# Edge stage: turns joined pair by pair, and scores put together from lifts, two masks and predicated copies

## The diff under test

The four turns are no longer walled off from each other: when a pair ends its last iteration, its outputs are combined and its next turn's first iteration begins, while the other pair is still in its scores (`across`, on each engine). The inputs of the first projection are read from `xT` itself instead of from the slot's copy.

The scores are put together in another way. ScalarE lifts all four types. GpSimd masks types 1 and 2, adds them, and adds the value that marks missing edges (now divided by ALPHA and put in ahead of the leaky maximum). VectorE copies type 4 over type 3 where the mask of type 4 is set, and that over GpSimd's sum where the type is at least 3 (`copy_predicated`). The scaling of the probabilities goes from VectorE to GpSimd. ScalarE keeps a slot's values ahead of the other slot's exponential, and VectorE takes the columns of the next scores between the two slots' chains.

```diff
+                def combine(i, pair):
+                    for s in pair:
                         pe.wait_ge(xctx_ok, turn(i, s))
                         for b in range(EB):
                             out = PS[:, Y[s], b * D:(b + 1) * D]
@@ -341,6 +328,39 @@
                             mm = pe.matmul(out, xctxT[s][:, b * S:(b + 1) * S], w_cbT[:, 1, :], start=False, stop=True)
                         mm.then_inc(combined_raw, 1)
...
+                def start(i, pair):
+                    for s in pair:
+                        pe.matmul(PS[:, X[s], 0:ET], w_plT[:, :], xT[:, bass.ds((i * NS + s) * ET, ET)], start=True, stop=True).then_inc(pl_raw, 1)
...
+                def iterations(i):
+                    with pe.Fori(1, T_ITER) as t:
+                        for pair in (EARLY, LATE):
+                            tail(i, t - 1, pair)
+                            head(i, t, pair)
...
+                with pe.Fori(0, TURNS - 1) as i:
+                    iterations(i)
+                    for pair in (EARLY, LATE):
+                        tail(i, T_ITER - 1, pair)
+                        combine(i, pair)
+                        start(i + 1, pair)
+                        for s in pair:
+                            pe.wait_ge(group_done, turn(i, s))
+                            pe.wait_ge(x_ok, turn(i + 1, s))
+                            pe.wait_ge(pl_ok, turn(i + 1, s))
+                        head(i + 1, 0, pair)
+                iterations(TURNS - 1)
+                for pair in (EARLY, LATE):
+                    tail(TURNS - 1, T_ITER - 1, pair)
+                    combine(TURNS - 1, pair)
...
-                def lift(i, t, s):
-
+                def lift(i, t, s, two):
                     act.wait_ge(c_raw, round_(i, t, s))
-                    for b in range(EB):
-                        for m in range(2):
-                            ins = act.activation(lifted[s][:, b, m, :], PS[:, X[s], (b * 2 + m) * S:(b * 2 + m + 1) * S],
+                    for m in (2 * two, 2 * two + 1):
+                        for b in range(EB):
+                            ins = act.activation(lifted[s][:, m, b, :], PS[:, (X, Y)[two][s], (b * 2 + m % 2) * S:(b * 2 + m % 2 + 1) * S],
...
+                def context(i, s):
+                    act.wait_ge(mu_raw, round_(i, T_ITER - 1, s))
+                    act.activation(xctxT[s][:, :], PS[:, X[s], ET:2 * ET], ACT.Identity, bias=b_mu).then_inc(xctx_ok, 1)
+
+                def take_x(i, s):
+                    act.activation(xg[s][:, :], xT[:, bass.ds((i * NS + s) * ET, ET)], ACT.Copy).then_inc(x_ok, 1)
+
+                def lifts(i, t_scores, scores, i_other, t, other):
+                    lift(i, t_scores, scores[0], 0)
+                    for s in other:
+                        keep_probT(i_other, t - 1, s)
+                    lift(i, t_scores, scores[0], 1)
+                    for two in range(2):
+                        lift(i, t_scores, scores[1], two)
+
                 def beside(i, t_scores, scores, t, other):
-
-                    for s in scores[:1]:
-                        lift(i, t_scores, s)
-                    for s in other:
-                        keep_probT(i, t - 1, s)
-                    for s in scores[1:]:
-                        lift(i, t_scores, s)
+                    lifts(i, t_scores, scores, i, t, other)
                     for s in other:
                         set_columns(i, t, s)
                     for s, o in zip(scores, other):
+                        keep_v(i, t, o)
                         exp(i, t_scores, s)
-                        keep_v(i, t, o)
...
+                with act.Fori(0, TURNS - 1) as i:
+                    iterations(i)
+                    across(i, T_ITER - 1, LATE, i, EARLY)
+                    across(i + 1, 0, EARLY, i, LATE)
...
-                def add_up(i, t, pair):
-
-                    for s in pair:
-                        pool.wait_ge(types_ok, types(i, s))
-                        pool.wait_ge(lifted_ok, round_(i, t, s))
-                        pool.tensor_tensor(scored[s][:, :, 0:2, :], lifted[s][:, :, :, :], is_type[s][:, :, 0:2, :], ALU.mult)\
-                            .then_inc(early_ok, 1)
-                        pool.wait_ge(early_ok, round_(i, t, s))
-                        pool.wait_ge(late_ok, round_(i, t, s))
-                        pool.tensor_tensor(half[s][:, :, :, :], scored[s][:, :, 0:2, :], scored[s][:, :, 2:4, :], ALU.add).then_inc(half_ok, 1)
+                def base(i, t, s):
+                    pool.wait_ge(types_ok, types(i, s))
+                    pool.wait_ge(lifted_ok, 2 * round_(i, t, s) - 1)
+                    pool.tensor_tensor(lifted[s][:, 0:2, :, :], lifted[s][:, 0:2, :, :], is_type[s][:, 0:2, :, :], ALU.mult).then_inc(masked_ok, 1)
+                    pool.wait_ge(masked_ok, round_(i, t, s))
+                    pool.tensor_tensor(lifted[s][:, 0, :, :], lifted[s][:, 0, :, :], lifted[s][:, 1, :, :], ALU.add).then_inc(summed_ok, 1)
+                    pool.wait_ge(summed_ok, round_(i, t, s))
+                    pool.tensor_tensor(edge[s][:, :, :], lifted[s][:, 0, :, :], no_edge[s][:, :, :], ALU.add).then_inc(base_ok, 1)
+
+                def to_prob(i, t, s):
+                    pool.wait_ge(inv_ok, round_(i, t, s))
+                    pool.tensor_tensor(prob[s][:, :, :], prob[s][:, :, :],
+                                       inv_sum[s][:, :].unsqueeze(2).to_broadcast([S, EB, S]), ALU.mult).then_inc(prob_ok, 1)
 
                 with pool.Fori(0, TURNS) as i:
-                    add_up(i, 0, EARLY)
-                    with pool.Fori(1, T_ITER) as t:
-                        add_up(i, t - 1, LATE)
-                        add_up(i, t, EARLY)
-                    add_up(i, T_ITER - 1, LATE)
+                    with pool.Fori(0, T_ITER) as t:
+                        for pair in (EARLY, LATE):
+                            for s in pair:
+                                base(i, t, s)
+                            for s in pair:
+                                to_prob(i, t, s)
...
                     for m in range(TYPES):
-                        dve.tensor_scalar(is_type[s][:, :, m, :], adj[:, groups, :], float(m + 1), None, ALU.is_equal).then_inc(types_ok, 1)
-                    dve.tensor_scalar(no_edge[s][:, :, :], adj[:, groups, :], 0.0, NO_EDGE, ALU.is_le, ALU.mult).then_inc(types_ok, 1)
+                        dve.tensor_scalar(is_type[s][:, m, :, :], adj[:, groups, :], float(m + 1), None, ALU.is_ge if m == 2 else ALU.is_equal)\
+                            .then_inc(types_ok, 1)
+                    dve.tensor_scalar(no_edge[s][:, :, :], adj[:, groups, :], 0.0, NO_EDGE / ALPHA, ALU.is_le, ALU.mult).then_inc(types_ok, 1)
...
-                def late_types(i, t, s):
-
+                def pick(into, s, m):
+                    dve.sem_inc(lift_seen, 1)
+                    dve.copy_predicated(into, is_type[s][:, m, :, :].bitcast(i32), lifted[s][:, m, :, :]).then_inc(picked_ok, 1)
+
+                def pick_last(i, t, s):
                     dve.wait_ge(types_ok, types(i, s))
-                    dve.wait_ge(ac_ok, round_(i, t, s))
-                    dve.wait_ge(c_raw, round_(i, t, s))
-                    for b in range(EB):
-                        for m in (2, 3):
-                            ins = dve.scalar_tensor_tensor(
-                                out=scored[s][:, b, m, :], in0=PS[:, Y[s], (b * 2 + m - 2) * S:(b * 2 + m - 1) * S],
-                                scalar=ac[s][:, b, m:m + 1], in1=is_type[s][:, b, m, :], op0=ALU.add, op1=ALU.mult)
-                    ins.then_inc(late_ok, 1)
-
-                def to_max(i, t, s):
-                    dve.wait_ge(half_ok, round_(i, t, s))
-                    dve.tensor_tensor(edge[s][:, :, :], half[s][:, :, 0, :], half[s][:, :, 1, :], ALU.add).then_inc(edge_ok, 1)
-                    dve.wait_ge(edge_ok, round_(i, t, s))
+                    dve.wait_ge(lifted_ok, 2 * round_(i, t, s))
+                    pick(lifted[s][:, 2, :, :], s, 3)
+
+                def pick_both(i, t, s):
+                    dve.wait_ge(base_ok, round_(i, t, s))
+                    dve.wait_ge(picked_ok, 2 * round_(i, t, s) - 1)
+                    pick(edge[s][:, :, :], s, 2)
+
+                def relu(i, t, s):
+                    dve.wait_ge(picked_ok, 2 * round_(i, t, s))
                     dve.scalar_tensor_tensor(out=logit[s][:, :, :], in0=edge[s][:, :, :], scalar=ALPHA, in1=edge[s][:, :, :],
                                              op0=ALU.mult, op1=ALU.max).then_inc(relu_ok, 1)
+
+                def to_max(i, t, s):
                     dve.wait_ge(relu_ok, round_(i, t, s))
-                    dve.tensor_tensor(logit[s][:, :, :], logit[s][:, :, :], no_edge[s][:, :, :], ALU.add).then_inc(open_ok, 1)
-                    dve.wait_ge(open_ok, round_(i, t, s))
```

(199 more changed lines are left out.)

34 lines of the change are left out of this document (6 added, 28 removed).

## The program it belongs to

```python
for t in range(T_ITER):                       # 4 iterations
    cmd = _lin(q_base, w_qt[t], b_qt[t])
    xc = x_ctx * var_drop
    pl = _lin(x_loc, w_pl, b_pl)
    pc = _lin(xc, w_pc, b_pc)
    x_joint = jnp.concatenate([x_loc, xc, pl * pc], axis=-1)
    q = _lin(x_joint, w_q, b_q)
    k = _lin(x_joint, w_k, b_k) * _lin(cmd, w_pk, b_pk)[:, None, :]
    v = _lin(x_joint, w_v, b_v) * _lin(cmd, w_pv, b_pv)[:, None, :]
    edge_score = jnp.zeros(adj.shape, jnp.float32)
    for i in range(n_types):                  # types 1 to 4 count
        if types >> i & 1 == 1:
            w1, w2 = (wes[i - 1, :d], wes[i - 1, d:])
            s = (q @ w1)[:, :, None] + (k @ w2)[:, None, :]
            edge_score = edge_score + jnp.where(adj == i, s, 0.0)
    e = jnp.where(edge_score > 0, edge_score, ALPHA * edge_score)
    logits = jnp.where(adj_pos, e, jnp.float32(-9000000000000000.0))
    prob = jax.nn.softmax(logits, axis=-1)
    message = jnp.einsum('bij,bjd->bid', prob, v)
    x_ctx = _lin(jnp.concatenate([xc, message], axis=-1), w_mu, b_mu)
return _lin(jnp.concatenate([x_loc, x_ctx], axis=-1), w_cb, b_cb)
```

## Baseline

| | |
|---|---|
| time, median of 3 runs | 1708.26 us (1704.08 to 1710.77) |
| profiled execution: time, span | 1708.65 us, 1706.9 us |
| PE busy over the span | 1345.7 us (79%) |
| DVE busy | 1196.3 us (70%) |
| ACT busy | 757.4 us (44%) |
| POOL busy | 639.6 us (37%) |
| 200 to 280 us, inside the edge stage: PE, DVE, ACT, POOL busy | 59.90, 62.09, 30.90, 27.36 of 80 us |
| GpSimd's masks, line 428, 128x512 | x64, 1271 ns each, 300.9 us idle before them, ended by ScalarE's lifts |
| GpSimd's adds, line 432, 128x512 | x64, 1334 ns each |

### Its profile

How to read it: one execution, slowest core, us unless ns; L and a number is a source line. 1 busy time by engine, 2 the same in 40 slices (tenths; PEclk the granted TensorE clock), 3 DMA queues, 4 the chain that set the end, 5 groups by cost and what they waited for, 6 DMA issues and landing times. The chain is left out here.

```text
span 1706.9 us, 32998 instructions
## 1 busy us (share of the span) xinstructions
PE 1345.7 (79%) x10056; PEld 968.6 (57%) x10056; DVE 1196.3 (70%) x3112; ACT 757.4 (44%) x2595; POOL 639.6 (37%) x873
## 2 busy tenths in 40 slices
PE   4786877877857889999985566659999996884995
PEld 3665656666635556666664444335555555763774
DVE  3787777868846678888873677658888884443554
ACT  1443443443417577778773233423333322331441
POOL 0442433424321112122211355645454522665663
PEclk9998999999979899999998677779999997897998
DMA  5000000000059992000000133441211103112334
GB/s 183 1 0 0 0 0 0 0 0 0 0 130 202 201 198 49 0 0 0 0 0 15 52 108 108 144 132 50 73 50 57 66 26 102 40 40 68 83 87 157
DMA packets 135914, 103.34 MB, mean 61 GB/s; under 512 B 26630, under 2 KB 126986, under 8 KB 133538
## 3 DMA queue, kind: packets, MB, share of 16 engines
q1 hardware_dynamic: 131298, 93.98, 22.6%
q0 software_dynamic: 4544, 8.47, 1.5%
HBM read 43.63 MB, written 59.70 MB: 61 GB/s over the span
## 5 line engine op out<-in xcount | busy, mean ns | idle before, releaser
L428 POOL TENSOR_TENSOR scored<-lifted,is_type 128x512 f32<-128x512 f32 x64 | 81.4, 1271 | 300.9 <-ACT lifted L362 300.9
L939 ACT ACTIVATE weight<-PS,head_nmax 128x128 f32<-128x128 f32 x512 | 144.8, 384 | 17.4 <-DVE head_nmax L1072 17.3
L1819 PE MATMUL PS<-x3T,diag 128*128 128x256 f32 x512 | 142.2, 401 | 0.6 <-DVE x3T L1940 0.5
L1877 ACT ACTIVATE diag<-ident,decay 128x128 f32<-128x128 f32 x256 | 86.3, 393 | 95.3 <-PE PS L1819 77.1
L369 ACT ACTIVATE prob<-logit,neg_max 128x128 f32<-128x128 f32 x128 | 50.0, 393 | 174.7 <-DVE neg_max L482 174.7
L1933 DVE SCALAR_TENSOR_TENSOR grown<-x3T,decay_now,PS 128x256 f32<-128x256 f32 x256 | 111.7, 477 | 17.8 <-PE PS L1808 3.4
L303 PE MATMUL PS<-ident,ac 128*128 128x128 f32 x512 | 72.6, 293 | 58.3 <-ACT v_tok L354 58.3
L1940 DVE TENSOR_SCALAR x3T<-PS 128x512 f32<-128x512 f32 x128 | 88.4, 691 | 17.7 <-PE PS L1819 11.7
L1072 DVE TENSOR_REDUCE head_nmax<-PS 128x4 f32<-128x512 f32 x128 | 85.3, 679 | 21.3 <-PE PS L800 21.3
L1819 PEld LDWEIGHTS PS<-x3T,diag 128*128 128x128 f32 x512 | 89.7, 195 | 17.7 <-ACT diag L1877 1.4
L303 PEld LDWEIGHTS PS<-ident,ac 128*128 128x128 f32 x512 | 60.5, 148 | 68.5 <-DVE ac L458 63.2
(11 more groups left out here) (343 smaller groups left out, 3727.8 us busy)
## 6 DMA issues: line engine op xcount, KB each, us to landing
rows_d<-no_row SPq DMA_DIRECT2D x7, 3640.0 KB, 43.1
x_part<-xn_d SPq DMA_DIRECT2D x16, 1024.0 KB, 4.6
xn_d<-xn_high SPq DMA_DIRECT2D x32, 256.0 KB, 2.7
xn_d<-xn_low SPq DMA_DIRECT2D x32, 256.0 KB, 2.9
xnT<-rows_d SPq DMA_DIRECT2D x78, 65.0 KB, 1.9
gateT<-y_d SPq DMA_DIRECT2D x16, 256.0 KB, 5.7
rows_d<-no_row SPq DMA_DIRECT2D x1, 3705.0 KB, 43.2
xT<-in_xT SPq DMA_DIRECT2D x1, 2048.0 KB, 8.8
```

Of the source, the lines that this page charges most:

```text
L428: pool.tensor_tensor(scored[s][:, :, 0:2, :], lifted[s][:, :, :, :], is_type[s][:, :, 0:2, :], ALU.mult)\
L939: ins = act.activation(weight[s][:, n, :], PS[:, 4 + 2 * s + r % 2, j * S:(j + 1) * S], ACT.Exp, bias=head_nmax[s][:, n:n + 1])
L1819: mm = pe.matmul(PS[:, bank(j, g), (g % 2) * DI:(g % 2 + 1) * DI], diag[:, j % DIAGS, g, :], state[(j - 1) % RING][:, g, :], start=False, ...
L1877: ins = act.activation(diag[:, j % DIAGS, g, :], ident[:, :], ACT.Copy, scale=decay[:, g, bass.ds(c * STEPS + j, 1)])
```

## Timing with the edit

New time over old: 0.9722, so faster.

| | before | after |
|---|---|---|
| time, median | 1708.74 us (1704.08 to 1710.77) | 1658.08 us (1656.2 to 1660.59) |
| ratio of the times, 95% interval | | 0.9722 (0.9706 to 0.9738) |
| span of the profiled execution | 1706.9 us | 1654.4 us |
| edge stage, first copy of inputs to last output | 34.1 to 487.4 us | 34.7 to 452.7 us |
| attention stage, to its last line 1106 (after: 1190) | to 918.6 us | to 868.8 us |

The kernel is 2.8% faster. Of the 52.5 us between the two profiled spans, the edge stage gave 34.7. But the attention stage, whose code is the same, took 431.2 us before and 416.1 us after: it gave 15.1. The rest gave 2.7.

What follows compares the result with a forecast made beforehand. No engine is full; TensorE's chain from probabilities to score transposes, with VectorE's and ScalarE's answers, sets the half round. 8 x 11.1 + 13 = 102 us a turn saves 35 us in three, plus 3 to 5: 1669 us, within 1645 to 1692.

Steps and rivals of the forecast that it cites:

- A turn falls to 102 us: Edge stage: eight halves of 11.1 us plus 13 us for crossings make 102 us a turn, 11.5 us under before.
- The half round: Inside an edge-stage turn, from one message copy to the next of its kind: 11.1 us instead of 11.7, not 10.3.
- the two crossing halves: Between joined turns, halves also carrying combine, new projections, type masks and VectorE's copies: each 6 to 7 us over plain.
- TensorE's 1.41 us wait: Inside a half round, TensorE's wait for the values' copy, which should mostly go.
- The predicated copies at 0.45 us: VectorE's four predicated copies in a half, near 0.45 us each, estimated from its other passes.
- The edge stage gains 38 to 40 us: Edge stage: 11.5 us a turn three times, so 35 us, and 3 to 5 us in the last turn.
- the turn before: Edge stage of the kernel before: about 113.5 us a turn, from first and last copies of a turn's inputs.
- The last turn: Fourth turn of the edge stage: a gain of 3 to 5 us.
- How the gain splits: Edge-stage turn: plain halves fall from 11.7 to 11.1 us; joining replaces the 31 or 32 us drain with crossings costing 13.
- the drain and refill between turns: Edge stage before: 31 or 32 us a turn in which one pair of batch slots has no partner.
- GpSimd's longer chain ends last in every half and makes it 13 us: Rival in the half round: 32 halves lose 42 us, more than joining gives, about 1718 us; chance of slower 0.05.
- Nothing outside the edge stage moves: Whole kernel: the change acts in the edge stage alone; no gain or loss was forecast for other stages.

## Review

### Why the prediction was right, and where it was wrong

The main cause of the faster time is in the edge stage: new scores and a new order inside a half round gave 22 us, joined turns 13 us. From its first message copy to its end the stage took 426.1 us before, 403.7 with the new scores and the turns walled off again (all four slots end a turn before the next begins), and 390.9 with the turns joined; the whole kernel took 1672.4 us with the turns walled off. Which of the edits to the scores and their order gave how much was not tried. The other 11 to 15 us came from the attention stage, at which the prediction did not look.

*A turn falls to 102 us.* Right: three turns took 103.7, 102.2 and 102.1 us. The half round was put at 11.1 us and took 11.14; the two crossing halves, in which a pair goes over to its next turn, were put at 6 to 7 us over a plain one each and took 18.3 and 17.1 us in the second crossing, 13.1 us over two plain ones (14.7 in the first, 13.0 in the last). TensorE's 1.41 us wait ahead of the score transposes went, and a wait of about 0.8 us for GpSimd's scaled probabilities came.

*The predicated copies at 0.45 us.* Right: medians of 0.45 and 0.50 us, with single ones up to 1.28 us.

*The edge stage gains 38 to 40 us.* It gained 34.7. The mis-sized term is the turn before: 113.5 us were read off first and last input copies, and 112.7 were there by the message copies. That is 2.4 us in three turns; the first joined turn was 1.6 us over the later two, with the granted clock in its crossing at 0.91 against 0.95. The last turn was put at 3 to 5 us and gave 5.1.

*How the gain splits.* The sum took a plain half from 11.7 to 11.1 us, 4 us in seven halves, and so left about 7 us a turn to the joining. The measured total agrees, the split does not. With new scores and walled turns a turn took 107.1 us, so the scores and their order are worth 5.6 us a turn (3.7 in the seven halves, 1.9 in the drain and refill between turns) and the joining 4.5. The sum had no term for a drain that gets shorter without any joining, and none for TensorE's clock. The drain took 32.6 us before, at a granted clock of 0.84; with walled turns it took 29.9 and 30.0 us at 0.89 and, with the same work, 32.1 us at 0.84. At an equal clock the new scores thus took some 0.5 us from the drain, an estimate from these rows; the rest of its gain came with the clock. The joined crossings ran at 0.91 to 0.95, so a part of what the joining gave is the clock too; how much was not measured apart.

*GpSimd's longer chain ends last in every half and makes it 13 us.* It does not: it now ends a wait of 0.8 us, and the half is 11.14 us.

*Nothing outside the edge stage moves.* That the change acts in the edge stage alone was the prediction's first sentence, its sum has no term for another stage, and there it failed. The attention stage became 15.1 us shorter with the same code. Before, TensorE stood idle four times, 14.4 us in all, a few matmuls before the end of a run of 128, and after three of the four its granted clock was 0.50 to 0.57 for some 4 us: of the 15.1 us 8.9 are idle time and 6.2 the same matmuls at a higher clock. When the kernel before was given 116 idle instructions ahead of that stage, at no cost, the waits went and it took 1695.1 us against 1706.1. When the changed kernel was given 140, so that the instructions stood a whole number of 256 from their old place, four waits of 2.40 to 5.48 us came back with the same 3, 4, 6 and 7 matmuls left. So the waits hang on where the instructions stand in the program, not on what the edge stage does: shown in both directions. Without this the changed kernel would have ended near 1708.7 - 34.7 = 1674.0 us, closer to the 1669 us forecast than the 1658.1 us measured. The forecast of the edge stage stands on its own; that the whole time came out below the forecast and not above it is luck.

That these are waits for instructions is seen in the DMA records. In each of the eight waits, four in the kernel before and four with the instructions put back, one packet of 16384 bytes moves on the instruction queue q8, and TensorE goes on 1.35 to 1.53 us after it has landed. In the wait that ends at 538.49 us the packet starts at 535.77 us and takes 1.31 us; in the one that ends at 565.98 us it starts at 563.29 us and takes 1.27 us. The queue moved 9 such packets in the first 190 us of the attention stage before and as many after, where no wait came of them; by the program the four waits lie about 512 instructions apart, and later passes through the same code had none. The Trainium skill (Runtime: NRT & Kernel Launch, section Instruction fetch mechanics) states that programs are fetched in blocks of 16 KiB, 256 instructions, the next while the current one runs, and that a block's boundary is mostly hidden. The sizes here agree; the hiding failed, by 2.4 to 5.5 us a time, where a block held almost nothing but back-to-back matmuls.

Why the packet came too late is argued only. All four waits fall between 535 and 625 us, while eight fills of some 3.6 MB each keep the DMA engines busy (204 GB/s from 520 to 560 us). In the same stage after the fills had landed, packets of the queue at 890.09 and 909.29 us went by without such a wait; that agrees with it, but there the blocks begin at other places in the code. No run left the fills out.

### What to carry to other kernels

Divide the trace by stages before any gain is credited to an edit: 15 of 52 us came from a stage that the change does not touch. Look at the clock beside each wait, since a wait can cost more than its own length. An idle engine inside an unbroken run of its own instructions, with no engine to wait for, calls for a test in which the same code is moved by some instructions of no use, and these must themselves fit into a wait, since 116 increments at one place cost 8.5 us. When two edits both attack a drain, run one of them alone before the gain is shared out.

### What the runs showed of the hardware that was not expected

- The place of identical code in TensorE's program was worth 11 us of 1706 (ratio 0.9934, 0.9915 to 0.9954).
- Three idle stretches of 3.70 to 4.12 us on TensorE were each followed by some 4 us at a granted clock of 0.50 to 0.57; after one of 2.60 us the clock stayed at 1.00.
- An increment of a semaphore on TensorE is not free: 53, 116, 121 and 140 of them ahead of the first matmul put it at 10.50, 20.12, 20.87 and 23.77 us, about 0.15 us for each.
- In the changed kernel the type masks took 0.28 us in the median and up to 1.35 us, the predicated copies 0.45 and 0.50 and up to 1.28 us; all 32 copies over 0.6 us and all 11 masks over 0.4 us ran beside a pass of GpSimd. The Trainium skill (SBUF — State Buffer, section Who interferes with whom) states that a VectorE instruction in a mode that uses the pair of ports it shares with GpSimd contends with GpSimd, and that whoever issues first holds the pair for the whole instruction. The rows of this case agree, for GpSimd's passes there took 0.6 to 1.45 us each; that the ports are the cause is not shown.
